# Routed expert blocks of two sizes: 128 rows, and 64 rows as pairs of column tiles

## The chip, the core and the metric

The kernel runs on one core of a Trainium2 chip. Its engines work side by side, each with its own stream of instructions and joined by semaphores: TensorE (PE in the profile; PEld are its weight loads), VectorE (DVE), ScalarE (ACT), GpSimd (POOL) and SyncE (SP), which here only issues DMAs. The metric is the device time of one execution in microseconds (us), taken as the median of several runs; lower is better.

## The reference, cut to what matters

576 tokens (16 images of 36 patches) of 256 channels go through four layers, each a token mixer and an expert stage, all in float32. Three of the expert stages are routed: a token is worked on only by the experts it chose. The first stage (ffn0) has 8 experts with a hidden width of 1024 and top 1; the other two (ffn2 and ffn3) a hidden width of 704, a gated unit and top 2, of 8 and of 7 experts, beside a shared expert that works on all tokens.

```python
# ffn0: top 1 of 8
h = jax.nn.silu(jnp.einsum('btd,df->btf', xn, W1[e]) + b1[e])
ye = jnp.einsum('btf,fd->btd', h, W2[e]) + b2[e]
out = jnp.where((top1_idx == e)[..., None], ye, out)
...
# ffn2: top 2 of 8 (ffn3: top 2 of 7, weights normed)
def _swiglu(t, a, b, c):
    return jax.nn.silu(t @ a) * (t @ c) @ b
for e in range(E):
    y = y + comb[:, e:e + 1] * _swiglu(xt, w1[e], w2[e], w3[e])
return y + _swiglu(x, sw1, sw2, sw3)
```

## The kernel before, in words

**Blocks.** A routed stage gathers its tokens by expert. `places` (VectorE) counts the tokens of each expert, gives every chosen token a row in the DRAM buffer `x_slots` (`posu`, ready with `pos_ready`) and writes the expert of each block into the table `eid` (`eid_ready`). GpSimd scatters the tokens to their rows. The buffer is cut into blocks of `SB` = 128 rows that belong to one expert each: 12 in ffn0, 16 in ffn2, 15 in ffn3 (`NBLK`), enough for any routing. Blocks are always worked on in full. Their results go to `y_slots`; GpSimd gathers them back by token (`L1412`) and VectorE adds them up (`collect`). The last `LASTS` blocks of a stage (1, 2 and 0) skip that way: PE multiplies their result with a matrix of places (`place_transposes`, `joined`). In ffn0 the rows of blocks 0 and 1 come by a product with a one-hot selection on PE (`x_chosen`, with `chosen_rows` on VectorE) instead of by DMA.

**A block on PE.** Up and down run in two halves (x = 0, 1) of the hidden width. The up product keeps a weight tile of 128x128 and streams the block's 128 rows; the down product keeps 128 rows of hidden values and streams 256 output channels. An instruction on float32 runs as two passes, so the trace counts twice what the listings below count. For block b PE's order is up(b, 0), down(b-1, 1), the transposes of the rows of block b+1 (`x_transposes`, `L547`), up(b, 1), down(b, 0). ScalarE does the activation, copies the result to `y_s` (`y_copy`) and the transposed rows to `xbT` (`x_copy`); in ffn2 and ffn3 VectorE multiplies gate and up.

**Weights.** All weights of the block's expert are loaded for every block, into one of two buffers `wbuf[b % 2]`, in two halves (1152 and 1024 KB in ffn2 and ffn3, twice 1026 in ffn0). SP does it in order: behind down(b, 0) the x rows of block b+2 and half 0 of its weights, then the result of block b, which waits for its copy, and behind down(b, 1) half 1:

```python
sp.wait_ge(sem("downd"), 2 * b + (2 * at + 1))
rows_in(b + 2, p)
half(e, p, 0)
rows_out(b, p)
sp.wait_ge(sem("downd"), 2 * b + (2 * at + 2))
half(e, p, 1)
```

`begin` loads the first two blocks' weights before the places are known. Blocks 0 and 1 of ffn0 have their weights in `wsh` and `wx0` since the start of the kernel; these two tiles later hold the shared experts of ffn2 and ffn3.

Of the kernel before, what the change touches and what calls it, by code (L numbers as in the profile page):

```python
# [52 lines left out]
SB = 128  # L53
NBLK = {"ffn0": (T + E * (SB - 1)) // SB, "ffn2": (2 * T + E * (SB - 1)) // SB, "ffn3": (2 * T + (E - 1) * (SB - 1)) // SB}
MAXB = max(NBLK.values())
NEXP = {"ffn0": E, "ffn2": E, "ffn3": E - 1}
LASTS = {"ffn0": 1, "ffn2": 2, "ffn3": 0}


def block_of(name, e):  # L60
    first = NEXP[name] - LASTS[name]
    return e if e < first else NBLK[name] - NEXP[name] + e
# [39 lines left out]
def tower(nc, patches, w_tok, w_rnn, w_moe0, b2_moe0, w_in, w_x, w_dt, w_out, w_l1, be2_l1, w_up, w_gates, w_down,  # L102
# [3 lines left out]
    with ctx:  # L106
# [87 lines left out]
        def part(at, *shape):  # L194
# [3 lines left out]
            if len(shape) == 1:  # L198
# [18 lines left out]
        wfirst = [wsh, wx0]  # L217
        wshared = {"ffn2": wsh, "ffn3": wx0}

        tab = {n: (tri[0:1, 5, 2 * MAXB * i:2 * MAXB * i + MAXB], tri[0:1, 5, 2 * MAXB * i + MAXB:2 * MAXB * (i + 1)],  # L220
                   tri[:, 6, 2 * E * i:2 * E * i + E], tri[:, 6, 2 * E * i + E:2 * E * (i + 1)]) for i, n in enumerate(NBLK)}
# [7 lines left out]
        nblk = sb("nblk", [TT, 3, E])  # L229
        wgt = sb("wgt", [TT, 2, NT])  # L230
        eid_f = sb("eid_f", [1, MAXB, E])
        eid_s = sb("eid_s", [1, MAXB])
# [71 lines left out]
        UNSENT = [NBLK[n] - 1 - i for n in NBLK for i in range(LASTS[n])]  # L304
        STAGE = {"ffn0": 0, "ffn2": 1, "ffn3": 2}
        BLK0, USE0 = {}, {}
        n_, u_ = 0, [0, 0]
        for name in STAGE:
            BLK0[name], USE0[name] = n_, tuple(u_)
            n_ += NBLK[name]  # L310
            u_ = [u_[0] + (NBLK[name] + 1) // 2, u_[1] + NBLK[name] // 2]
        ALLB, ALLU = n_, u_
        SHN = {"ffn2": 0, "ffn3": 2 * CS}
        SCAT = [NT, 3 * NT, 5 * NT]

        def weights_of(name, b, p):
            return wfirst[b] if name == "ffn0" and isinstance(b, int) and b < 2 else wbuf[p]

        def over_blocks(eng, nb, emit):

            emit(0, 0, 0)
            with eng.Fori(0, (nb - 1) // 2) as i:
                emit(2 * i + 1, i, 1)
                emit(2 * i + 2, i + 1, 0)
            if nb % 2 == 0:
                emit(nb - 1, (nb - 1) // 2, 1)
# [12 lines left out]
        def _(sp):  # L339
# [20 lines left out]
            for e in range(2):  # L360
                load(wfirst[e][:, 0:sum(HLEN["ffn0"])], w_moe0[e], f"e{e}")
# [4 lines left out]
            sp.wait_ge(sem("pool_const"), 2)  # L366
            for b in range(MAXB):
                sp.dma_start(x_slots[SB * b:SB * (b + 1), :], zrow[:, :]).then_inc(sem("slots_zero"), 16)
            for b in UNSENT:
                sp.dma_start(y_slots[SB * b:SB * (b + 1), :], zrow[:, :]).then_inc(sem("slots_zero"), 16)  # L370

            def expert_blocks(name, w):
# [13 lines left out]
                def rows_in(b, p):  # L386
                    sp.dma_start(xslot[p], x_slots[bass.ds(SB * b, SB), :]).then_inc(sem(f"x{p}"), 16)

                def rows_out(b, p):
                    sp.wait_ge(sem("y_sb"), b + (at + 1 + 2))  # L390
                    sp.dma_start(y_slots[bass.ds(SB * b, SB), :], y_s[p]).then_inc(sem(f"y{p}"), 16)

                def emit(b, hb, p, last=False):
                    if not last:
                        e = expert_of(b + 2)
                        sp.wait_ge(sem("downd"), 2 * b + (2 * at + 1))
                        rows_in(b + 2, p)
                        half(e, p, 0)
                    rows_out(b, p)
                    if not last:  # L400
                        sp.wait_ge(sem("downd"), 2 * b + (2 * at + 2))
                        half(e, p, 1)

                b0 = 2 if name in ONE_HOT else 0

                def begin():
                    for p in range(2):
                        for x in range(2):
                            half(b0 + p, p, x)

                def run():
# [4 lines left out]
                    for p in range(2):  # L416
                        rows_in(b0 + p, p)
                    for b in range(b0):
                        rows_out(b, b)
                    emit(b0, b0 // 2, 0)  # L420
                    with sp.Fori(b0 // 2, (nb - 3) // 2) as i:
                        emit(2 * i + 1, i, 1)
                        emit(2 * i + 2, i + 1, 0)
                    if nb % 2 == 0:
                        emit(nb - 3, (nb - 4) // 2, 1)
                    for b in range(nb - 2, nb - LASTS[name]):
                        emit(b, b // 2, b % 2, last=True)
                    for b in range(nb - LASTS[name], nb):
                        sp.wait_ge(sem("y_sb"), b + (at + 1 + 2))
                        sp.sem_inc(sem(f"y{b % 2}"), 16)  # L430
# [40 lines left out]
            begin()  # L471
            load(wx0[:, :], w_sh3, "sh3")
            run()
# [13 lines left out]
        def _(pe):  # L487
# [50 lines left out]
            def routed(name):  # L538
# [12 lines left out]
                def x_chosen(b):  # L551

                    pe.wait_ge(sem("one_hot"), 2 * ONE_HOT.index(name) + b + 1)
                    for d in range(KD):
                        for j in range(NT):
                            last = mm(PS[:, 7 - b, SB * d:SB * (d + 1)], tile(XH, j)[:, 128 * d:128 * (d + 1)],
                                      one_hot[b][0:TILE_N[j], j, :], j == 0, j == NT - 1)
# [1658 lines left out]
```

## Time and profile before

| | us |
|---|---|
| runs | 811.2, 812.35, 818.18 |
| median | 812.35 |
| the profiled execution | 809.84 |
| its span | 808.0 |
| PE busy, share of the span | 736.6, 91% |
| weight loads on PE busy | 575.7, 71% |
| VectorE, ScalarE, GpSimd busy | 350.1, 253.7, 133.4 |
| mean granted clock of PE | 0.995 of full speed |

The first pass of the routed blocks is at 99.07 us of the span in ffn0, at 476.63 in ffn2 and at 670.49 in ffn3. The granted clock has two levels, 2.4 GHz (1.00 in the rows) and 1.2 GHz (0.50). A busy share over the whole span mixes stages with different limits, so the stages are read one by one. In the timeline a row's first two numbers are its start and its length in us; neighbours of one line are joined into one row (x56 passes), and the bracket at its end is the idle time before it and what ended that.

### The profile page before, as it was taken

Reading aid. Unit: us, or ns where it says so; the run is one execution under the profiler, and the core shown is the slowest. Engines: PE = TensorE matmul, PEld = TensorE weight load, DVE = VectorE, ACT = ScalarE, POOL = GpSimd, SP = SyncE. Lnnn points to the kernel's source line nnn. Section 1 sums busy time; section 2 is a strip of 40 time slices with the busy share of each in tenths; the row PEclk is TensorE's granted clock in tenths of the full one; section 3 lists DMA queues with packets and bytes.
Section 4 is the critical chain, followed back from the end, with each engine's and each line's share of the span. In section 5 each row is a group of like instructions: output and inputs, shape, how many; then the busy total and the mean of one; then the engine's idle time right before and its main releaser. Section 6 shows DMA issues by size and latency. Waiting matters only on the chain.

```text
span 808.0 us, 13258 instructions
## 1 busy us (share of the span) xinstructions
PE 736.6 (91%) x4752; PEld 575.7 (71%) x4752; DVE 350.1 (43%) x992; ACT 253.7 (31%) x596; POOL 133.4 (17%) x100
## 2 busy tenths in 40 slices
PE   8988899999866598989988999999998999999996
PEld 6466598996533355765754679999985558999985
DVE  3227640003799966467668531111137632111113
ACT  1223244442633404462692222221221212222211
POOL 2000110002089910113050120000040040000004
PEclk9999999999999999999999999999999999999999
DMA  8950017994545320000001719989860514998953
GB/s 316 386 215 1 8 50 247 316 331 168 174 138 153 87 118 0 1 2 0 1 1 45 307 59 313 323 311 322 294 216 3 220 60 141 320 326 310 337 190 95
DMA packets 39414, 139.46 MB, mean 173 GB/s; under 512 B 5712, under 2 KB 20368, under 8 KB 27984
## 3 DMA queue, kind: packets, MB, share of 16 engines
q1 hardware_dynamic: 37136, 133.06, 46.9%
q0 software_dynamic: 2240, 5.90, 2.3%
q8 instruction: 23, 0.38, 0.2%
q14 instruction: 15, 0.12, 0.0%
HBM read 127.58 MB, written 11.35 MB: 172 GB/s over the span
## 4 chain that ended last, share of the span: by engine, by line
PE 60%; DVE 15%; issue 9%; DMA 6%; ACT 4%; POOL 4%; SPq 0%; DVEq 0%; POOLq 0%; ACTq 0%
PE PS L489 57%; DVE arena L1901 4%; DMA arena<-x_slots 2%; DMA arena<-bc_scratch 1%; POOL arena L1412 1%; PE PS L547 1%; POOL arena L1425 1%; DMA arena<-w_moe 1%; PE PS L512 1%; DVE stats L1493 1%; ACT arena L1181 1%; DVE stats L1486 1%; POOL arena L1438 1%; DVE arena L2026 1%; DMA arena<-y_slots,posu 1%
## 5 line engine op out<-in xcount | busy, mean ns | idle before, releaser
L489 PE MATMUL PS<-arena 128*128 128x128 f32 (+2 forms) x2454 | 367.4, 309 | 10.9 <-DVE arena L2029 3.1
L489 PEld LDWEIGHTS PS<-arena 128*128 128x128 f32 x2454 | 325.4, 191 | 40.5 <-issue 8.4
L1694 DVE TENSOR_TENSOR arena<-arena,PS 128x384 f32<-128x384 f32 (+1 forms) x62 | 30.2, 488 | 199.2 <-ACT arena L1106 199.2
L489 PE MATMUL PS<-warm 128*128 128x512 bf16 (+2 forms) x441 | 98.3, 357 | 5.0 <-DVE rs L1477 3.7
L1106 ACT ACTIVATE arena<-PS 128x384 f32<-128x384 f32 x62 | 30.4, 490 | 162.9 <-PE PS L489 162.9
L1412 POOL DMA_INDIRECT arena<-y_slots,posu x25 | 23.8, 953 | 337.1 <-DMA y_slots<-arena 330.4
L489 PEld LDWEIGHTS PS<-warm 128*128 128x128 bf16 (+1 forms) x441 | 39.4, 101 | 46.5 <-DVE rs L1477 6.9
L1425 POOL TENSOR_TENSOR arena<-arena 128x1152 f32<-128x1152 f32 x16 | 56.3, 3522 | 34.3 <-DVE arena L1901 34.3
L489 PE MATMUL PS<-arena,ident 128*128 128x512 f32 (+1 forms) x128 | 38.0, 440 | 22.3 <-POOL arena L1425 22.3
L1399 POOL DMA_INDIRECT x_slots<-XH,posu x25 | 24.2, 967 | 170.6 <-DVE posu L1646 163.9
L1706 DVE SCALAR_TENSOR_TENSOR H<-arena,wgt,H 128x256 f32<-128x256 f32 (+1 forms) x25 | 12.0, 481 | 87.3 <-DMA arena<-y_slots,posu 86.9
L489 PEld LDWEIGHTS PS<-arena,ident 128*128 128x128 f32 x128 | 20.5, 190 | 40.1 <-POOL arena L1425 24.8
L1901 DVE TENSOR_TENSOR_SCAN arena<-PS,arena 128x576 f32<-128x576 f32 x32 | 41.6, 1340 | 0.1
L1241 ACT ACTIVATE PS<-arena 128x560 f32<-128x560 f32 x32 | 23.3, 731 | 36.3 <-DVE arena L1901 36.3
L1054 ACT ACTIVATE dev<-rs 128x5 f32<-128x5 f32 x19 | 4.1, 216 | 94.6 <-DVE rs L1477 94.6
L1111 ACT ACTIVATE arena<-PS,arena 128x128 f32<-128x128 f32 x80 | 22.8, 368 | 33.4 <-PE PS L489 33.4
L1119 ACT ACTIVATE arena<-PS 128x256 f32<-128x256 f32 x43 | 16.5, 383 | 40.6 <-PE PS L489 40.6
L489 PE MATMUL PS<-arena,wrnn_s 128*64 128x64 f32 x560 | 24.0, 228 | 3.9
L489 PEld LDWEIGHTS PS<-arena,wrnn_s 128*64 128x64 f32 x560 | 19.2, 138 | 11.7 <-ACT arena L1181 11.2
L1433 POOL TENSOR_TENSOR arena<-arena,rowv 128x512 f32<-128x512 f32 (+1 forms) x12 | 13.6, 1159 | 78.1 <-ACT arena L1288 78.1
L489 PE MATMUL PS<-XT,wx 128*128 128x384 f32 (+1 forms) x96 | 25.3, 409 | 0.5 <-ACT arena L1119 0.5
L1893 DVE TENSOR_TENSOR arena<-arena 128x1152 f32<-128x1152 f32 x16 | 21.7, 1358 | 1.4 <-DMA arena<-bc_scratch 0.7
(286 smaller groups left out, 840.6 us busy)
## 6 DMA issues: line engine op xcount, KB each, us to landing
arena<-w_moe SPq DMA_DIRECT2D x31, 1152.0 KB, 5.6
arena<-w_moe SPq DMA_DIRECT2D x31, 1024.0 KB, 5.4
arena<-w_moe SPq DMA_DIRECT2D x20, 1026.0 KB, 5.3
arena<-bc_scratch SPq DMA_DIRECT2D x32, 288.0 KB, 3.9
arena<-x_slots SPq DMA_DIRECT2D x41, 128.0 KB, 2.8
y_slots<-arena SPq DMA_DIRECT2D x40, 128.0 KB, 1.9
wx<-w_sh SPq DMA_DIRECT2D x1, 2176.0 KB, 16.3
wsh<-w_moe SPq DMA_DIRECT2D x1, 2052.0 KB, 15.3
```

The source lines that it names most:

```text
L489: return nc.tensor.matmul(out_, l, r, start=start, stop=stop, skip_group_check=True)
L1106: nc.scalar.activation(sg_s[x][:, 0:3 * SB], PS[:, 2 * x, 0:3 * SB], ACT.Silu)\
L1111: last = nc.scalar.activation(hid_b[x][:, SB * c:SB * (c + 1)], PS[:, 2 * x, SB * c:SB * (c + 1)], ACT.Silu, bias=weights_of(name, b, p)[: ...
L1119: nc.scalar.activation(y_s[p], PS[:, 4 + p, 0:D], ACT.Copy).then_inc(sem("y_sb"), 1)
L1241: nc.scalar.activation(inner(dA[d]), inner(dl[:, d, :]), ACT.Exp, scale=A_s[:, d, bass.ds(n, 1)])\
L1399: pool.indirect_dma_start(x_slots, bass.IndirectOffsetOnAxis(ap=posu[0:TILE_N[j], k, j:j + 1], axis=0), tile(XH, j), None).then_inc(sem("s ...
L1412: pool.indirect_dma_start(Yg[0:TILE_N[j], k, j * D:(j + 1) * D], None, y_slots[0:SB * NBLK[name], :], bass.IndirectOffsetOnAxis(ap=posu[0: ...
L1425: nc.gpsimd.tensor_tensor(hC[:, n % 2, :, :], hs_[:, n % 2, :, :], bcC[:, n:n + 1, :].to_broadcast([128, KD, T]), ALU.mult)\
L1433: nc.gpsimd.tensor_tensor(u, u, row("g2", D, e)[0:TILE_N[j], None, :].to_broadcast([TILE_N[j], n, D]), ALU.mult)\
L1694: ins = v.tensor_tensor(hid_b[x][:, 0:full], sg_s[x][:, 0:full], PS[:, 2 * x + 1, 0:full], ALU.mult)
L1893: v.tensor_tensor(dBx[:, n % 2, :, :], dx[:, :, :], bcB[:, n:n + 1, :].to_broadcast([128, KD, T]), ALU.mult)\
L1901: v.tensor_tensor_scan(hs_[:, n % 2, d], dA[d], dBx[:, n % 2, d], 0.0, ALU.mult, ALU.add)\
```

## The change

Blocks come in two sizes: P blocks of 128 rows as before, and S blocks of 64 (`HB`). `KINDS` says which block of a stage is which: 9 S and 4 P in ffn0, 8 S and 9 P in ffn2, 8 S and 8 P in ffn3, 13, 17 and 16 blocks in all. A product of an S block is cut into two tiles of 64 output columns of the array, which are given one after the other: up as 64x64 pairs (each with half of the weight tile), down as 64x128 pairs (each with half of the output channels). `places` now cuts the rows of an expert into halves of 64; the first two or three blocks of a stage are S blocks of fixed experts (`FIXED_S`), then pairs of halves go to P blocks and an odd half to an S block. The positions are finished before the table of experts, and before the shared product that stood between the two. One block is joined on PE in ffn0 and in ffn2, none in ffn3 (`LASTS`; two in ffn2 before).

Some weights are held: block 0 of ffn0 in `wsh`, and the last block of ffn0 and of ffn2 in `wx0`, loaded ahead of the stage; so the load of the shared expert of ffn3 moves from before the routed blocks of ffn2 to behind them. Each engine runs four blocks written out, a loop over an S and a P block (2, 5 and 5 turns) and the rest written out; SP's blocks are all written out.

```diff
+SB, HB = 128, 64
+HEAD = 4
+TURNS = {"ffn0": 2, "ffn2": 5, "ffn3": 5}
+KINDS = {"ffn0": "SSSP" + "SP" * 2 + "SSSS" + "P", "ffn2": "SSPP" + "SP" * 5 + "SP" + "P", "ffn3": "SSPP" + "SP" * 5 + "SP"}
+FIXED_S = {"ffn0": 3, "ffn2": 2, "ffn3": 2}
+LASTS = {"ffn0": 1, "ffn2": 1, "ffn3": 0}
+NBLK = {n: len(k) for n, k in KINDS.items()}
-LASTS = {"ffn0": 1, "ffn2": 2, "ffn3": 0}
...
+        def held(name, b):
+            if isinstance(b, int):
+                if name == "ffn0" and b == 0:
+                    return wsh, "ld_e0", 16
+                if b >= NBLK[name] - LASTS[name]:
+                    return wx0, "ld_e1", 16 * (1 + STAGE[name])
+            return None
...
+            for b in range(HEAD):
+                one(b)
+            with eng.Fori(HEAD // 2, HEAD // 2 + TURNS[name]) as i:
+                emit(2 * i, i, 0, "S", "P", "P")
+                emit(2 * i + 1, i, 1, "P", "S", "S")
+            for b in range(HEAD + 2 * TURNS[name], NBLK[name]):
+                one(b)
...
                 def begin():
-                    for p in range(2):
+                    for b in ((1, 2) if name in ONE_HOT else (0, 1)):
                         for x in range(2):
-                            half(b0 + p, p, x)
+                            half(b, b % 2, x)
...
+                    for b in range(nb):
+                        n = b + 2
+                        loads = b0 // 2 <= b and n < sent
+                        if loads:
+                            e = expert_of(n)
+                        if loads or b0 <= b < nb - 2:
+                            sp.wait_ge(sem("downd"), 2 * b + (2 * at + 1))
+                        if b0 <= b < nb - 2:
+                            rows_in(n)
+                        if loads:
+                            half(e, b % 2, 0)
+                        if b < sent:
+                            rows_out(b)
+                        else:
+                            sp.wait_ge(sem("y_sb"), b + (at + 1 + 2))
+                            sp.sem_inc(sem(f"y{b % 2}"), 16)
+                        if loads:
+                            sp.wait_ge(sem("downd"), 2 * b + (2 * at + 2))
+                            half(e, b % 2, 1)
...
             begin()
+            load(wx0[:, :], w_moe2[E - 1], "e1")
+            run()
             load(wx0[:, :], w_sh3, "sh3")
-            run()
...
+                            if kind == "P":
+                                last = mm(PS[:, 2 * x + v_, at_:at_ + SB], w_[:, o_:o_ + 128], xbT[p][:, k, :],
+                                          k == 0, k == KD - 1)
+                            else:
+                                for c in range(2):
+                                    last = mm(PS[64 * c:64 * (c + 1), 2 * x + v_, at_:at_ + HB],
+                                              w_[:, o_ + 64 * c:o_ + 64 * (c + 1)], xbT[p][:, k, 0:HB], k == 0, k == KD - 1)
...
+                        if kind == "P":
+                            last = mm(PS[:, 4 + p, 0:D], hid_b[x][:, SB * c:SB * (c + 1)], wd[:, D * c:D * (c + 1)], start, stop)
+                        else:
+                            for h in range(2):
+                                last = mm(PS[64 * h:64 * (h + 1), 4 + p, 128 * h:128 * (h + 1)], hid_b[x][:, SB * c:SB * c + HB],
+                                          wd[:, D * c + 128 * h:D * c + 128 * (h + 1)], start, stop)
...
+                    if kind == "P":
+                        last = nc.scalar.activation(y_s[p], PS[:, 4 + p, 0:D], ACT.Copy)
+                    else:
+                        for h in range(2):
+                            last = nc.scalar.activation(y_s[p][0:HB, 128 * h:128 * (h + 1)],
+                                                        PS[64 * h:64 * (h + 1), 4 + p, 128 * h:128 * (h + 1)], ACT.Copy)
```

On PE, the loop over blocks of ffn2 held two blocks of the same shape. The listing below is one of them in the kernel before (a PE instruction with its output and inputs, the columns of the kept tile and the columns streamed, and how many in a row; an ISA row is a wait).

```order
L489 MATMUL PS<-arena 128x128 x12
L585 ISA
L489 MATMUL PS<-arena 128x256 x3
L545 ISA
L547 MATMUL PS<-ident,arena 128x128 x2
L489 MATMUL PS<-arena 128x128 x10
L585 ISA
L489 MATMUL PS<-arena 128x256 x3
```

The same loop of PE in the changed kernel holds an S and a P block; these rows begin with the up half 0 of the S block and end with the S block's down half 1 inside the P block.

```order
L558 MATMUL PS<-arena 64x64 x24
L661 ISA
L558 MATMUL PS<-arena 128x256 x3
L614 REGISTER_ALU
L616 MATMUL PS<-ident,arena 128x128 x2
L558 MATMUL PS<-arena 64x64 x20
L661 ISA
L558 MATMUL PS<-arena 64x128 x6
L638 REGISTER_ALU
L558 MATMUL PS<-arena 128x128 x12
L661 REGISTER_ALU
L558 MATMUL PS<-arena 64x128 x6
```

The products of the two blocks interleave as before, so full tiles and column tiles alternate, three changes each way in a turn of the loop.

On SP, the loads ahead of the routed blocks of ffn2 ended in the kernel before with the shared expert of ffn3.

```order
L384 DMA arena<-w_moe2 128x2304
L384 DMA arena<-w_moe2 128x2048
L384 DMA arena<-w_moe2 128x2304
L384 DMA arena<-w_moe2 128x2048
L341 DMA wx0<-w_sh3 128x4352
L387 DMA arena<-x_slots 128x256 x2
```

Now an expert of ffn2 stands there, and at the end of the routed blocks of ffn2 SP's rows, with the last two stored results, are these.

```order
L458 DMA arena<-x_slots 128x256
L463 DMA y_slots<-arena 64x256
L463 DMA y_slots<-arena 128x256
L408 DMA wx0<-w_sh3 128x4352
L451 DMA arena<-w_moe3 128x2304
```

The shared expert of ffn3 is loaded behind the last stored result of ffn2, and ahead of the first weights of ffn3.

## Rows read from the trace of the kernel before

**Rows 1.** Windows: length, busy PE, PEld, DVE, ACT, POOL, clock, DMA share, GB/s

```profile
131.00:181.00 50.00, 49.22 (x343) 45.86 (x343) 0.00 (x0) 21.22 (x73) 0.00 (x0) 1.00 0.92 323
443.00:456.00 13.00, 12.46 (x69) 8.08 (x68) 7.08 (x42) 4.87 (x8) 0.00 (x0) 1.00 1.00 425
495.00:585.00 90.00, 88.67 (x664) 83.71 (x663) 13.92 (x33) 19.39 (x47) 0.00 (x0) 1.00 0.91 315
680.00:776.00 96.00, 95.92 (x721) 91.17 (x720) 15.74 (x37) 20.79 (x51) 0.00 (x0) 1.00 0.90 322
```

**Rows 2.** Chain of waits in ffn3 and in ffn0

```profile
681.13 0.22 PE PS L547 x2
681.35 7.51 PE PS L489 x56
...
142.96 7.03 PE PS L489 x48
```

**Rows 3.** Column tiles: timeline row, a group, a group of 60 to 72

```profile
40.39 0.68 PE L489 MATMUL PS<-arena,wrnn_s 128*64 128x64 f32 x16
...
L489 PE MATMUL PS<-arena 128*64 128x128 f32 x24 | 1.5, 277 | 0.0
...
L489 PEld LDWEIGHTS PS<-wrnn_s,arena 128*64 128x64 f32 x8 | 0.4, 136 | 0.3 <-issue 0.3
```

**Rows 4.** Timeline of SP and PE in ffn2's loop

```profile
506.65 0.34 SPq L387 DMA_DIRECT2D arena<-x_slots  x1
507.32 0.33 SPq L384 DMA_DIRECT2D arena<-w_moe  x1
...
510.28 0.38 PE L547 MATMUL PS<-ident,arena 128*128 128x128 f32 x2
```

**Rows 5.** DMA issues of ffn0, ffn2, ffn3: KB, median us to landing

```profile
arena<-w_moe SPq DMA_DIRECT2D x16, 1026.0 KB, 5.2
arena<-x_slots SPq DMA_DIRECT2D x8, 128.0 KB, 2.7
...
arena<-w_moe SPq DMA_DIRECT2D x13, 1152.0 KB, 5.8
...
arena<-w_moe SPq DMA_DIRECT2D x13, 1152.0 KB, 5.4
```

**Rows 6.** Timeline, first pass and last stored y but one of ffn3

```profile
670.49 2.92 PE L489 MATMUL PS<-arena 128*128 128x128 f32 x24 [0.56 <-ACT arena L1095]
...
782.29 0.35 SPq L391 DMA_DIRECT2D y_slots<-arena  x1
```

**Rows 7.** Timeline, ffn2 from its first pass to its end

```profile
476.63 2.92 PE L489 MATMUL PS<-arena 128*128 128x128 f32 x24 [0.56 <-ACT arena L1095]
...
590.16 0.35 SPq L391 DMA_DIRECT2D y_slots<-arena  x1
...
606.48 0.69 DVE L1720 TENSOR_TENSOR H<-H,PS 128x512 f32<-128x512 f32 x1 [1.38 <-PE PS L489]
...
611.96 0.17 DVE L1487 BATCH_NORM_AGGREGATE mv<-stats 64x2 f32<-64x6 f32 x1
```

**Rows 8.** Timeline of ffn0: positions, x rows, first load, last y

```profile
97.50 0.17 DVE L1646 CAST posu<-pos 128x5 uint32<-128x5 f32 x1
...
105.61 0.81 SPq L387 DMA_DIRECT2D arena<-x_slots  x2
...
123.47 0.36 SPq L384 DMA_DIRECT2D arena<-w_moe  x1
...
186.67 0.35 SPq L391 DMA_DIRECT2D y_slots<-arena  x1
```

**Rows 9.** Timeline of VectorE in ffn2's placement

```profile
457.61 0.55 DVE L1675 TENSOR_TENSOR arena<-arena,PS 128x384 f32<-128x384 f32 x1 [0.37 <-ACT arena L1155]
```

**Rows 10.** Windows where the clock falls

```profile
320.00:322.00 2.00, 1.10 (x8) 0.84 (x8) 1.97 (x5) 2.00 (x6) 0.00 (x0) 1.00 0.00 0
...
324.00:326.00 2.00, 2.00 (x6) 1.54 (x5) 0.00 (x0) 0.33 (x2) 0.00 (x0) 0.50 0.03 8
```

More of the change, by code:

```diff
@@ L50, with free_blocks, slot_of, enough @@
 NEG = -3.0e38
-SB = 128
-NBLK = {"ffn0": (T + E * (SB - 1)) // SB, "ffn2": (2 * T + E * (SB - 1)) // SB, "ffn3": (2 * T + (E - 1) * (SB - 1)) // SB}
-MAXB = max(NBLK.values())
-NEXP = {"ffn0": E, "ffn2": E, "ffn3": E - 1}
-LASTS = {"ffn0": 1, "ffn2": 2, "ffn3": 0}
-def block_of(name, e):
-    first = NEXP[name] - LASTS[name]
-    return e if e < first else NBLK[name] - NEXP[name] + e
+SB, HB = 128, 64
+NEXP = {"ffn0": E, "ffn2": E, "ffn3": E - 1}
+CHOICES = {"ffn0": 1, "ffn2": 2, "ffn3": 2}
+HEAD = 4
[4 more added lines that the diff above has]
+NBLK = {n: len(k) for n, k in KINDS.items()}
+MAXB = max(NBLK.values())
+def free_blocks(name, kind):
+    return [b for b in range(FIXED_S[name], NBLK[name] - LASTS[name]) if KINDS[name][b] == kind]
+NP = {n: len(free_blocks(n, "P")) for n in NBLK}
+NS_ = {n: len(free_blocks(n, "S")) for n in NBLK}
+def slot_of(name, b):
+    if b < FIXED_S[name]:
+        return SB * NP[name] + HB * (NS_[name] + b)
+    if b >= NBLK[name] - LASTS[name]:
+        return SB * NP[name] + HB * (NS_[name] + FIXED_S[name]) + SB * (b - NBLK[name] + LASTS[name])
+    at = free_blocks(name, KINDS[name][b]).index(b)
+    return SB * at if KINDS[name][b] == "P" else SB * NP[name] + HB * at
+def enough(name):
+    rows, ne, p, s = CHOICES[name] * T, NEXP[name], NP[name], NS_[name]
+    for small in range(LASTS[name] + 1):
+        halves = (rows - small + (ne - small) * (HB - 1)) // HB - FIXED_S[name] - 2 * (LASTS[name] - small)
+        for odd in range(ne - small + 1):
+            pairs = (halves - odd) // 2
+            if pairs >= 0 and (odd + 2 * max(pairs - p, 0) > s + max(p - pairs, 0)):
+                return False
+    return True
+assert all(enough(n) for n in NBLK)
+SLOTS = {n: SB * NP[n] + HB * (NS_[n] + FIXED_S[n]) + SB * LASTS[n] for n in NBLK}
+XROWS = max(SLOTS.values())
+assert XROWS % SB == 0
 ONE_HOT = ("ffn0",)
@@ L310, in tower @@
             n_ += NBLK[name]
             u_ = [u_[0] + (NBLK[name] + 1) // 2, u_[1] + NBLK[name] // 2]
-        ALLB, ALLU = n_, u_
+            for b in range(int(name == "ffn0"), NBLK[name] - LASTS[name]):
+                w_[b % 2] += 1
+        ALLB = n_
         SHN = {"ffn2": 0, "ffn3": 2 * CS}
         SCAT = [NT, 3 * NT, 5 * NT]
-        def weights_of(name, b, p):
[L317 to L326, printed above, removed]
+        def held(name, b):
+            if isinstance(b, int):
+                if name == "ffn0" and b == 0:
+                    return wsh, "ld_e0", 16
+                if b >= NBLK[name] - LASTS[name]:
+                    return wx0, "ld_e1", 16 * (1 + STAGE[name])
+            return None
@@ L415, in run @@
                     sp.wait_ge(sem("scattered"), 16 * SCAT[s])
[L416 to L430, printed above, removed]
+                    for b in range(b0, b0 + 2):
+                        rows_in(b)
+                    for b in range(nb):
[17 more added lines that the diff above has]
+                            half(e, b % 2, 1)
                 return begin, run
@@ L1005, in _ @@
             shared("ffn2", [128] * CS, ranked=True)
-            for i in range(2):
-                place_transposes("ffn2", NBLK["ffn2"] - 2 + i, 2 * (1 - i))
+            place_transposes("ffn2", NBLK["ffn2"] - 1, 2)
             idle_products(8)
-            pe.wait_ge(sem("placeT"), LASTS["ffn0"] + 2)
+            pe.wait_ge(sem("placeT"), LASTS["ffn0"] + LASTS["ffn2"])
             routed("ffn2")
@@ L1355, in _ @@
             shared("ffn2", CS)
-            for i in range(2):
-                place_copies("ffn2", NBLK["ffn2"] - 2 + i, 2 * (1 - i))
+            place_copies("ffn2", NBLK["ffn2"] - 1, 2)
             routed("ffn2")
@@ L1688, in routed, with emit @@
                 link(v.memset(hid_b[1][64:128, part_chunk:3 * SB], 0.0))
-                def emit(b, hb, p):
+                def emit(b, hb, p, kind, before, after):
+                    n_ = SB if kind == "P" else HB
                     for x in range(2):
```

314 lines of the change are left out of this document (172 added, 142 removed).

## The prediction, made before the changed kernel ran

> **What bounds the kernel now.** I read the busy time by stage first. In the routed loops of the three stages TensorE (PE) is busy 98 to 100% of the time at a granted clock of 1.00, while the DMA engines are busy 90 to 92% and move 315 to 323 GB/s; elsewhere the same engines carry 425 GB/s at a share of 1.00 [rows 1]. So PE sets the pace, and the weight loads come next, close behind. The chain of waits agrees: in ffn3 it is PE alone, two transposes (0.22 us) and then 7.51 us of 56 passes, block after block, a period of 7.72; in ffn0 0.22 + 7.03 = 7.25 [rows 2]. A change that makes PE's blocks shorter is therefore paid only until the loads become the end that comes last.
>
> From those rows a pass costs 0.110 us at 128 columns and 0.221 at 256 (44 and 12 of them make 7.5). A P block of ffn2 and ffn3 is up half 0 2.65, up half 1 2.21, and 1.33 for each half of down; in ffn0 each half costs 1.77.
>
> **What an S block costs.** The nearest rows are the recurrent steps at the start of the kernel, the only pairs of column tiles there are. A step of 16 passes of 64 columns takes 0.68 us, of which the last pass is 0.23 [rows 3], so (0.68 - 0.23) / 7 = 0.064 us a pair at most; half of the full pass is 0.055. I take 0.06. For the shape of down (two tiles of 128 columns) 24 passes are 1.5 us busy [rows 3], 0.125 a pair with their ends, and half of 0.221 is 0.111, which I take. An S block is then 1.44 + 1.20 + 2 x 0.67 + 0.22 = 4.2 us in ffn2 and ffn3 (7.72 for P), and 0.96, 0.96, 0.89, 0.89, 0.22 = 3.9 in ffn0 (7.25). All S blocks of a stage get the whole weights of an expert, as a P block does: what is saved is PE time, not bytes.
>
> A switch between full passes and column tiles may cost something: at such a place 8 weight loads have 0.3 us of idle time before them [rows 3]; the other end is nothing. I take 0.15 each, six for a pair of an S and a P block, two of them on the chain of loads below. The Trainium skill, TensorEngine Tiling (Array Packing), section Tiling Modes, says that a change of tiling mode drains TensorE, which the 0.3 us fits; at 0.3 in place of 0.15 the twelve pairs of ffn2 and ffn3 would cost 3.6 us more.
>
> **The loop that takes PE's place.** In ffn2 and ffn3 PE needs 4.2 + 7.7 + 0.9 = 12.8 us for an S and a P (now 15.44 for two blocks), and nothing else must be faster for it. But the two weight buffers alternate: a P block's buffer is free only behind the previous P's down. SP then issues the x rows, then half 0. In the rows, down ends 3.98 us (2.65 + 1.33) ahead of the next transposes at 510.28, at 506.30; the x rows are issued at 506.65, the half at 507.32 [rows 4]: 0.35 + 0.6. The half lands L later, PE starts 0.1 after it, and up 2.65, S's down 0.67, transposes 0.22, up 2.21, down 1.33 and two switches (0.3) close the loop: T = 0.35 + 0.6 + L + 0.1 + 7.4 = 8.4 + L. In the trace the first halves of 1152 KB land after a median of 5.4 us in ffn3 and 5.8 in ffn2 [rows 5]. That gives T = 13.8 and 14.2 for a pair, above PE's 12.8, below the 15.44 of now. So a pair saves 1.2 to 1.6 us rather than the 2.6 that PE alone would give. The bytes (4.75 MB a pair) would take 11.2 us at 425 GB/s, and pass at 343 here, so the rate doesn't bind if 425 can be had; that they already make the engines busy 0.90 of 15.44 = 13.9 us is the upper end, the same as T.
>
> **ffn3** (16 blocks, 15 before). Block 0 (S) takes 3.8, then block 2 (the first P that waits for its load) starts at 3.8 + 0.95 + 5.4 + 0.1 = 10.2 and is at its first down's end at 17.6; block 3 (P) adds 7.7; six pairs of 13.8 follow: the last block's down half 0 ends 108.2 after the stage's first pass. Now: first pass at 670.49, y of block 13 issued at 782.29 [rows 6], its last block's first down 2.75 later (2.21 + 1.33 - the 0.8 from down to that issue), at +114.5. **-6.3.** Each us on L is 7 us (six pairs and the head).
>
> **ffn2** (17 blocks, 16 before). The same with 5.8: 25.7 + 6 x 14.2 = 111.0, and the y of block 15 is issued after up half 0 and down half 1 of block 16 (2.65 + 1.33 + 0.8): +115.8. Now the y of block 13 is issued at 590.16, 113.5 after 476.63 [rows 7], because two blocks aren't gathered but joined on PE; of these one is left. The gathers start behind the last y that is stored. The row at 606.48 shows VectorE waiting 1.38 us for PE there, so the gathered rows had been added 606.48 - 1.38 - 590.16 = 14.9 after that y; 5.65 later (611.96 + 0.17 - 606.48) the stage is through [rows 7]. Behind the change nothing of PE is left to wait for at that point (its last block ends some 6 us after that y), so the end is 115.8 + 14.9 + 5.6 = 136.3, against 135.5 now. The stage gives back at its tail what the loop won: **+0.8.** The load of w_sh3, issued just behind that y, goes beside the gathers: its 2.2 MB are 5 us at 425 GB/s beside 12 us of gathers: 0 to 1.5 us as an estimate, I take **+0.7**.
>
> **ffn0** (13 blocks, 12 before; nine weight loads in the run, for blocks 3 to 11). Places are ready later: some four more dependent VectorE steps, each like the last one (0.17) [rows 8] and under 0.3 with its gap, 0 to 1.5 us, I take 1. The x rows that are issued at 105.61 now go out at 106.6, arrive 2.7 later (median) [rows 5, 8], and transposes, copy, up and down of block 1 end at 112; then the first load of the run goes out, where it goes out at 123.47 now. The loads are nearly all there is from then on: three P blocks one after the other on one buffer take 0.95 + 5.2 + 0.1, then up, S's down, transposes, up and down (6.4) and 0.3: 13 us each, and the four S blocks behind them ask for 2.2 MB each in about 5.1, which is the full 425 GB/s. I charge 20.4 MB at 350 GB/s (a little above the 343 of the pair in ffn3): 58.5, and 2.2 for the last half to land (5.2 less its own 3.0): 172.7. Up, down half 0, up of block 12, down half 1, switches and the copy (5.8) bring the last stored y to 178.5; now 186.67 [rows 8]. The five gathers behind it are as now. **-8.2.** The chain without any shortage of bytes gives 176.3 (-10.4), the 323 GB/s of now [rows 1] 183.1 (-3.6).
>
> At nothing I cost the zeroing on GpSimd and the fewer zero stores (before the stages, beside the recurrent steps), and the unrolled loop on SP (the same issues). ScalarE and VectorE have shorter operations on S blocks, and are 22 and 15% busy in ffn2's loop [rows 1]. In ffn2 and ffn3 the positions are on the way to block 0 too (scatters, then x rows); the added steps are paid by the shared product that now comes behind them, 0.55 with 0.37 of waiting for ScalarE in front [rows 9]. If it doesn't pay, a stage loses the 1 us of ffn0.
>
> **Sum.** -6.3 + 0.8 + 0.7 - 8.2 = -13.0. The profiled execution took 809.84 us (span 808.0), so 796.8; that execution is 2.5 below the median of the runs, 812.35, and against the median it is **799**. What a measurement of this kernel can tell from no change is about 1%, 8.1 us.
>
> **Rivals.** (1) *The loads come faster.* With L at ffn0's 5.2 [rows 5] in both stages: -1.4 and -4.2, and ffn0 at its chain: -2.2: 791; with free switches 788. For it: a half is issued when the one before has nearly landed. (2) *The loads take it all, and the kernel is slower.* The place is half 0 of the P blocks. If with more bytes per us a half lands 1.2 later (6.6 and 7.0), T is 15.0 and 15.4, the loop wins nothing for one more block and the lost hiding in ffn2: 14 x 1.2 = +16.8, and ffn0 at 323 GB/s +4.6: 799 + 21.4 = 820. It decides from L = 6.3 and 6.7, where 14 x 0.94 has eaten the 13. For it: the DMA share of 0.90 to 0.92; half a MB at 323 rather than 425 GB/s is 0.9 us of a half. Against: a P's half 0 follows more than 5 us behind the S's last half, and 425 is seen. (3) *The clock falls in ffn0.* Block 1's selection waits for VectorE behind the longer places, and PE, with half as long passes for block 0, idles some 2 to 3 us in front of it (six or seven steps of up to 0.3, and 1 us less of passes over them). The one place where the clock falls has PE busy 1.10 of 2 us at 1.00 and 0.50 four us later [rows 10]. Passes at half speed around blocks 0 and 1 cost 2 to 4 us, in part hidden by the x rows: 802. (4) *The pairs don't run beside each other*, so that an S costs PE what a P costs. Then a pair takes 15.44 + 0.9, ffn3 gains a block (+11), ffn2 the same and its hiding (+16), ffn0 a block (+6): 845. A page speaks for it: the Trainium skill, TensorE: Matmul & The Clock Gate, Part 3, The mechanism, says that a weight load goes beside passes in flight only where the row group differs, and these pairs share theirs. The measurement decides: the steps' 0.064 us a pair [rows 3] is with a weight load for every pass.
>
> **How the numbers follow.** Forecast 0.58, (1) 0.12, (2) 0.14, (3) 0.12, (4) 0.04. The forecast with its bounds (switches 0 to 0.3, L +-0.4, ffn0 -10.4 to -3.6) spans 791 to 808. The range goes from (1)'s end, 788, to 814, the forecast's upper bounds met together and the near part of (2); beyond it lie (4), most of (2) and a little below, 0.19. Faster than 804.2: four fifths of the forecast, (1), two thirds of (3): 0.61. Slower than 820.4: (4) and over half of (2): 0.12. The rest is 0.27.
>
> **What would show it.** In the loops of ffn2 and ffn3 PE's idle time should be some 1 to 1.5 us a pair, in front of a P block's up half 0, released by the DMA of w_moe; a pair 13.8 to 14.2 us; S up halves 1.4 and 1.2. If PE's share there stays over 97%, (4) or dear switches hold; if a pair is over 15, (2). The last stored y should be issued 116 after ffn2's first pass and the end come 20 to 21 later. In ffn0 the first load of the run should go out near 112 and the last stored y near 178. The forecast is wrong above all if L moves, at 14 us for each us.

## The result and the profile after

The changed kernel takes 827.46 us (median of 10 runs, 824.14 to 829.78), the kernel before 813.6 in as many runs beside it: 1.0166 times the time, 95% interval 1.0133 to 1.0198. It is slower, where 799 was forecast, and outside the range of 788 to 814. The profiled execution has a span of 827.9 us against 808.0, 19.9 more. By stage, from the anchors of [rows 6 to 8] and those that answer to them:

| us | before | after | forecast for the difference | measured |
|---|---|---|---|---|
| ffn0, to its last statistics (200.9, 204.9 of the span) | | | -8.2 | +3.9 |
| ffn2, first pass to last statistics | 135.5 | 146.1 | +1.5 | +10.6 |
| ffn3, first pass to the first store of `out` | 133.3 | 139.0 | -6.3 | +5.7 |

The rest of the span moved by -0.3. The two anchors of before that [rows 6 to 8] do not have are the end of ffn0 and the first store of `out`:

```profile
200.75 0.17 DVE L1487 BATCH_NORM_AGGREGATE mv<-stats 64x2 f32<-64x6 f32 x1
...
803.78 2.37 SPq L482 DMA_DIRECT2D out<-H  x5
```

The anchors of after, from its timeline (ffn0's end, ffn2's first pass, its last stored y and end, ffn3's first pass, the store of `out`):

```profile
204.69 0.17 DVE L1565 BATCH_NORM_AGGREGATE mv<-stats 64x2 f32<-64x6 f32 x1
...
479.44 1.62 PE L558 MATMUL PS<-arena 128*64 128x64 f32 x48 [0.46 <-ACT arena L1170]
...
602.87 0.34 SPq L463 DMA_DIRECT2D y_slots<-arena  x1
...
625.39 0.17 DVE L1565 BATCH_NORM_AGGREGATE mv<-stats 64x2 f32<-64x6 f32 x1
...
684.71 1.62 PE L558 MATMUL PS<-arena 128*64 128x64 f32 x48 [0.46 <-ACT arena L1170]
...
823.72 0.82 SPq L551 DMA_DIRECT2D out<-H  x2
```

PE did what the sum said: up half 0 of an S block is 1.62 us with its last pass, 1.44 was forecast without. But PE no longer sets the pace. The windows of the two loops (columns as in [rows 1]) have it busy 87 to 89% of the time, and the DMA engines move no more than before:

```profile
495.00:590.00 95.00, 84.10 (x1054) 73.87 (x1054) 13.49 (x38) 19.66 (x55) 0.00 (x0) 0.98 0.90 314
705.00:795.00 90.00, 78.09 (x1009) 68.29 (x1007) 12.78 (x36) 18.78 (x53) 0.00 (x0) 0.98 0.89 317
```

The chain of waits in ffn3 shows what does. In [rows 2] it was PE alone; now it goes from PE into the x rows, block after block, and now and then into a half 0 of weights (the last line is that of a P block):

```profile
707.21 3.54 PE PS L558 x26
710.75 0.02 issue
710.77 3.56 DMA arena<-x_slots
714.33 0.04 issue
714.37 0.44 PE PS L616 x2
714.81 2.00 PE PS L558 x52
716.81 0.02 issue
716.82 4.75 DMA arena<-x_slots
721.57 0.04 issue
721.62 0.44 PE PS L616 x2
...
757.73 6.55 DMA arena<-w_moe
```

From 684 to 800 us the two kinds have like shares of this chain, 23.2% for x rows and 23.7% for weights. So have PE's waits over the whole kernel (us in total, times, longest), where the kernel before had 1.4 us for x rows and 1.2 for weights:

```profile
PE PS L558 <- DMA arena<-w_moe: 23.1, 20, 2.6
PE PS L616 <- DMA arena<-x_slots: 22.7, 23, 2.6
```

The 3.54 us are up half 1 and down half 0 of a P block, the 2.00 those of an S block. Behind each, SP asks for the rows of the block after the next; they land 3.6 and 4.8 us later, and only then come that block's transposes, in the middle of the block between. The loop has a price of its own: for a pair 3.54 + 2.00, two transposes of 0.44, the two landings and 0.12 of gaps. With 3.56 and 4.75 that is 14.85; the P blocks' half 0 is issued every 15.5 us there (711.28 to 788.76, five pairs), against 13.8 forecast. The DMA issues of 705 to 785 us (KB, median us to landing) show the x rows of S blocks later than before ([rows 5]: 2.7), and the first halves too (5.4):

```profile
arena<-w_moe SPq DMA_DIRECT2D x10, 1152.0 KB, 7.0
...
arena<-x_slots SPq DMA_DIRECT2D x5, 128.0 KB, 3.4
arena<-x_slots SPq DMA_DIRECT2D x5, 64.0 KB, 4.8
```

An S block's rows are half as many bytes and land last. They go out sooner behind a weight half than the others do: 1.2 to 2.8 us after the issue of a P block's half 1, a transfer of 1024 KB, where a P block's rows go out 2.6 to 3.7 us after an S block's half 1, and the kernel before had 2.5 to 3.6 in ffn2. That the half in front holds them up fits this, but no run changed that order alone. In SP's timeline one of them goes out 1.27 us behind:

```profile
745.63 0.33 SPq L451 DMA_DIRECT2D arena<-w_moe  x1
746.90 0.46 SPq L458 DMA_DIRECT2D arena<-x_slots  x1
747.56 1.14 SPq L451 DMA_DIRECT2D arena<-w_moe  x1
```

### The profile page after: what moved, and what is told of

Its sections match the earlier page's. It is cut to its first block, busy times and chain, and to the rows that moved or that the text cites. A ratio compares the mean times of both kernels' runs of the same rounds, so it can differ in the third digit from the quotient of the medians.

```text
span 827.9 us, 16024 instructions
## 1 busy us (share of the span) xinstructions
PE 699.1 (84%) x6271; PEld 523.7 (63%) x6271; DVE 351.4 (42%) x1032; ACT 254.5 (31%) x638; POOL 133.6 (16%) x102
## 4 chain that ended last, share of the span: by engine, by line
PE 40%; DMA 22%; DVE 16%; issue 10%; POOL 5%; ACT 4%; SPq 1%; DVEq 0%; POOLq 0%; ACTq 0%
PE PS L558 37%; DMA arena<-x_slots 13%; DMA arena<-w_moe 5%; DVE arena L2002 4%; PE PS L616 2%; DMA arena<-y_slots,posu 2%; POOL x_slots L1477 2%; POOL arena L1490 1%; PE PS L581 1%; DVE stats L1571 1%; ACT arena L1258 1%; DMA y_slots<-arena 1%; DVE stats L1564 1%; POOL arena L1516 1%; DMA arena<-w_tok 1%
## 5 line engine op out<-in xcount | busy, mean ns | idle before, releaser
L558 PE MATMUL PS<-arena 128*64 128x64 f32 (+4 forms) x3828 | 316.6, 267 | 33.6 <-DMA arena<-w_moe 23.1
L558 PEld LDWEIGHTS PS<-arena 128*64 128x64 f32 (+1 forms) x3828 | 269.9, 158 | 71.9 <-issue 31.3
L1794 DVE TENSOR_TENSOR arena<-arena,PS 128x384 f32<-128x384 f32 (+1 forms) x66 | 26.8, 407 | 210.8 <-ACT arena L1182 210.7
L558 PE MATMUL PS<-warm 128*128 128x512 bf16 (+2 forms) x441 | 100.7, 363 | 17.7 <-DVE rs L1555 16.4
L1182 ACT ACTIVATE arena<-PS 128x384 f32<-128x384 f32 (+1 forms) x66 | 27.2, 413 | 160.4 <-PE PS L558 160.4
L558 PEld LDWEIGHTS PS<-arena,ident 128*128 128x128 f32 x128 | 20.5, 190 | 39.3 <-POOL arena L1503 24.0
L616 PE MATMUL PS<-ident,arena 128*128 128x128 f32 x88 | 18.8, 295 | 22.7 <-DMA arena<-x_slots 22.7
L1187 ACT ACTIVATE arena<-PS,arena 128x64 f32<-128x64 f32 (+1 forms) x88 | 21.7, 329 | 31.2 <-PE PS L558 31.2
L616 PEld LDWEIGHTS PS<-ident,arena 128*128 128x128 f32 x88 | 9.4, 141 | 33.1 <-DMA arena<-x_slots 30.4
L558 PE MATMUL PS<-arena,wx 128*128 128x128 f32 (+2 forms) x124 | 23.4, 332 | 3.0 <-DVE arena L1774 3.0
```

The lines of the kernel that those rows point to most:

```text
L558: return nc.tensor.matmul(out_, l, r, start=start, stop=stop, skip_group_check=True)
L616: last = nc.tensor.transpose(PS[:, 7 - p, SB * d:SB * (d + 1)], xslot[p][:, 128 * d:128 * (d + 1)], ident[:, :])
L1182: nc.scalar.activation(firsts(sg_s[x][:, 0:3 * SB], n_), firsts(PS[:, 2 * x, 0:3 * SB], n_), ACT.Silu)\
L1187: last = nc.scalar.activation(hid_b[x][:, SB * c:SB * c + n_], PS[:, 2 * x, SB * c:SB * c + n_], ACT.Silu, bias=weights_of(name, b, p)[:, ...
L1794: ins = v.tensor_tensor(firsts(hid_b[x][:, 0:full], n_), firsts(sg_s[x][:, 0:full], n_), firsts(PS[:, 2 * x + 1, 0:full], n_), ALU.mult)
```

## The experiments

Theory A, made from that trace: two loops through DMAs end last, the x rows (above) and half 0 of the P blocks (the forecast's T). Theory B: column tiles, changes of tiling or the clock make PE's own work dear. Theory C: the DMA engines can't carry more bytes per us. Each run's ratio is to the kernel before on the same chip.

| run | us | ratio, 95% interval |
|---|---|---|
| changed kernel | 827.46 | 1.0166 (1.0133 to 1.0198) |
| x rows one block earlier (e1) | 817.58 | 1.0065 (1.0035 to 1.0095) |
| half the bytes (e2) | 790.78 | 0.9727 (0.9677 to 0.9778) |
| S blocks on full passes (e3) | 861.13 | 1.0601 (1.054 to 1.0663) |
| three buffers, x rows earlier (e4) | 790.95 | 0.9745 (0.9693 to 0.9798) |
| loops written out (e5) | 826.26 | 1.015 (1.0102 to 1.0198) |
| three buffers, x rows late (e6) | 824.11 | 1.0123 (1.0063 to 1.0183) |
| e4 with w_sh3 behind the gathers (e7) | 786.41 | 0.9673 (0.9629 to 0.9717) |
| e7 with idle products (e8) | 787.08 | 0.9678 (0.9633 to 0.9722) |
| e7 with an earlier third load (e9) | 787.04 | 0.9636 (0.9577 to 0.9696) |
| e1 with w_sh3 behind the gathers (e10) | 812.77 | 0.9958 (0.9916 to 1.0) |
| kernel before, half the bytes (e11) | 806.62 | 0.9886 (0.9825 to 0.9946) |
| changed kernel, idle products in the waits (e12) | 824.62 | 1.0167 (1.011 to 1.0224) |

**e1.** The buffer of a block's x rows is free as soon as down half 0 of the block before it is through, since its transposes stand ahead of that on PE.

```diff
-                        if b0 <= b < nb - 2:
+                        if b == b0:
                             rows_in(n)
+                        if b0 <= b < nb - 3:
+                            rows_in(n + 1)
```

> The rows of a block are read from x_slots one block earlier; nothing else changes. Theory A (the chain through a P block's weight loads ends last; a pair is 8.4 + L + a wait for the x rows in the middle of the P block, which the trace after shows as 1.1 to 1.4 us, behind the weight halves queued ahead of them): the wait goes, a pair falls from 15.5 to about 14.6, 12 pairs and the P blocks of ffn0 give 8 to 14 us, 813 to 819. Theory B (the column tiles and the changes of tiling, or the clock with them, make PE's own work dear): within 3 us of the changed kernel. Theory C (the DMA engines cannot carry more bytes per us than now): within 3 us as well.

10 us faster than the changed kernel, as A had it. PE's waits for x rows fall from 22.7 to 3.9 us over the kernel, and those for weights grow from 23.1 to 35.9. In ffn3's loop PE waits for no x rows any more, and a pair takes 14.05 us, from the stored y of two blocks of a kind (13.9 to 14.3 in the four pairs from 725.74 to 782.00; the one before them, with a half 0 that landed after 7.5 us, took 15.95):

```profile
754.08 0.33 SPq L463 DMA_DIRECT2D y_slots<-arena  x1
...
768.13 0.33 SPq L463 DMA_DIRECT2D y_slots<-arena  x1
```

The forecast's 13.8 for the loop through half 0 is right once the other loop is gone. The rows do not land sooner everywhere (the DMA issues there: 4.6 us for 128 KB); they are only asked for in time.

**e2.** Half the columns of every weight half that is loaded in the run.

```diff
-                def half(e, p, x):
+                def half(e, p, x, part=1):
-                    n_ = HLEN[name][x]
+                    n_ = HLEN[name][x] // part
...
-                            half(e, b % 2, 0)
+                            half(e, b % 2, 0, 2)
...
```

> The weight loads of the run bring only the first half of the columns of each half, so the products of those blocks use stale weights; all passes stay. Theory A and theory C: the half lands about 1.5 us sooner and half the bytes pass, PE ends last at 13 us a pair, 785 to 800. Theory B: PE's own work is the limit, over 815.

790.78: theory B falls, since all passes are still there. It doesn't tell A from C.

**e3.** S blocks without column tiles.

```diff
-                                for c in range(2):
-                                    last = mm(PS[64 * c:64 * (c + 1), 2 * x + v_, at_:at_ + HB],
-                                              w_[:, o_ + 64 * c:o_ + 64 * (c + 1)], xbT[p][:, k, 0:HB], k == 0, k == KD - 1)
+                                last = mm(PS[:, 2 * x + v_, at_:at_ + HB], w_[:, o_:o_ + 128], xbT[p][:, k, 0:HB],
+                                          k == 0, k == KD - 1)
...
```

The down product and the copy of its result are turned back in the same way.

> S blocks on full passes: up keeps the 128x128 weight tile and streams 64 columns, down keeps 64 hidden columns and streams 256; no column tiles and no change of tiling in the routed blocks. Theory A: up costs the same, each down half of an S block 0.67 us more, one of them on the chain of a pair: 0 to 10 us slower than the changed kernel, 827 to 837. Theory B: at least 8 us faster, under 819. Theory C: the same as the changed kernel within 3.

861.13, far above what any theory had. A full pass that streams 64 columns is hardly cheaper than one that streams 128: by shape, from 705 to 795 us, 264 of the one are busy for 31.0 us (0.117 each) and 220 of the other for 26.6 (0.121).

```profile
L558 PE MATMUL PS<-arena 128*128 128x64 f32 x264 | 31.0, 273 | 0.5 <-ACT arena L1167 0.5
L558 PE MATMUL PS<-arena 128*128 128x128 f32 x220 | 26.6, 277 | 0.0
...
743.34 8.10 PE L558 MATMUL PS<-arena 128*128 128x64 f32 x56
751.82 0.44 PE L616 MATMUL PS<-ident,arena 128*128 128x128 f32 x2 [0.38 <-DMA arena<-x_slots]
752.10 7.67 PE L558 MATMUL PS<-arena 128*128 128x128 f32 x56
```

The timeline's rows of 56 passes mix two blocks: each holds up half 1 and both halves of down of one block, and up half 0 of the next. So 8.10 and 7.67 are not the prices of an S and of a P block, but the two together are no shorter than two P blocks.

So the column tiles do bring what the forecast took them to bring, and the run is a second verdict against B. It is also near to what rival (4) would have looked like: PE busy 98% and one more block a stage. The 16 us above the 845 of (4) were not traced.

**e4.** A third weight buffer, `wsh`, which is free during the routed blocks; a block's weights are asked for three blocks ahead, and the x rows as in e1. The loops are written out, since the buffers turn by three.

```diff
-            return held(name, b)[0] if held(name, b) else wbuf[p]
+            return held(name, b)[0] if held(name, b) else (*wbuf, wsh)[LOADN[name, b][0]]
...
                         n = b + 2
-                        loads = b0 // 2 <= b and n < sent
+                        loads = n + 1 < sent
...
-                            half(e, b % 2, 0)
+                            half(e, n + 1, 0)
...
```

> A third weight buffer (the tile of the shared expert of ffn2, free during the routed blocks) and the x rows one block earlier; weights are loaded three blocks ahead, the loops of PE, ScalarE and VectorE are written out. The same products and the same bytes. Theory A: the wait for a P block's half 0 is hidden, PE ends last, 12.9 to 13.5 us a pair: 785 to 800. Theory B: over 815. Theory C: the bytes still take 15 us a pair, over 815, and PE waits for w_moe as often as before.

790.95, with all bytes: C falls as the cause, though this kernel's own loads come near that end (376 GB/s at a share of 1.00 between 155 and 165 us). The chain of waits in ffn3 is PE alone again, and a pair is 0.22 + 5.65 + 0.37 + 6.57 = 12.8 us, the forecast's sum of PE's work with its six changes of tiling:

```profile
715.17 0.22 PE PS L623 x2
715.39 5.66 PE PS L565 x88
721.04 0.37 PE PS L623 x2
721.41 6.57 PE PS L565 x80
727.98 0.22 PE PS L623 x2
```

ffn0 is 7.1 us shorter than before with it (last statistics at 193.63), ffn2 130.7 and ffn3 124.1 us long.

**e5.** The loops of e4 alone (`for b in range(HEAD, NBLK[name]): one(b)` in place of the loop).

> The changed kernel with the loops over blocks written out on PE, ScalarE and VectorE, as the kernel with three buffers has them; nothing else. Theory A (two waits of PE in the chain through a P block: x rows and half 0) and theory C (bytes): as the changed kernel, 824 to 831. If the turns of the loops were what cost time, under 815.

826.26: nothing of e4's gain is from there.

**e6.** e4 without the edit of e1.

> The kernel with three buffers, but with the x rows asked for as late as in the changed kernel. Theory A with the x rows as an end of their own: they queue behind up to four halves and land 6 us later, PE needs them 3.3 us after their buffer is free and now waits for them in every block, 2 to 3 us: over 810. If the wait for x rows were only a part of the wait for half 0 (the weights alone limit): within 4 us of the kernel with three buffers, 787 to 795.

824.11. The x rows are an end of their own: PE never waits for weights of the routed blocks, and the kernel is nearly where it was. Its waits for x rows over the kernel, and the chain in ffn3, which goes from PE into the x rows only:

```profile
PE PS L621 <- DMA arena<-x_slots: 39.4, 24, 5.9
...
713.89 3.54 DMA arena<-x_slots
717.44 0.04 issue
717.48 0.44 PE PS L621 x2
717.92 2.00 PE PS L563 x52
719.92 0.02 issue
719.93 4.41 DMA arena<-x_slots
```

My estimate of 6 us to land was too high; medians of 3.1 and 4.8 were enough. By stage, with the changed kernel, e1, e6 and e4 in this order, the last statistics of ffn0 are at 204.9, 204.1, 204.8 and 193.8 us; ffn2 is 146.1, 140.7, 147.1 and 130.7 us long, ffn3 139.0, 133.4, 132.6 and 124.1. One loop relieved alone gives 6.4 us at most in a stage, both together 11 to 15.4.

**e7 and e10.** In the trace after, `w_sh3` goes out at 608.08 beside the gathers, and VectorE waits 6.02 us for a gathered row. Here SP waits for the last gather first.

```diff
-            load(wx0[:, :], w_sh3, "sh3")
+            sp.wait_ge(sem(f"row1{NT - 1}"), 16)
+            load(wx0[:, :], w_sh3, "sh3")
```

> The kernel with three buffers, with w_sh3 loaded only when the last gather of ffn2 has landed. If that load holds up the gathers (rows of the trace after show VectorE waiting 6 us for one of them), the tail of ffn2 from the last stored y falls from about 22.8 to 20.5 us, and the time by 2: 787 to 790. If the gathers are just slow, the tail stays.

> The changed kernel with two buffers as it is, the x rows one block earlier and w_sh3 behind the gathers. Theory A: the wait for x rows and the tail of ffn2 go, the wait for half 0 stays, a pair is 13.9 us: 813 to 817, still not under the kernel before.

e7: from the last stored y to the last statistics 20.2 us, where after and e4 have 22.7 and the forecast had 20.5.

```profile
576.50 0.33 SPq L462 DMA_DIRECT2D y_slots<-arena  x1
...
596.53 0.17 DVE L1574 BATCH_NORM_AGGREGATE mv<-stats 64x2 f32<-64x6 f32 x1
```

e10, with two buffers, ends where the kernel before is (0.9916 to 1.0).

**e8 and e12.** Idle products, which nobody reads, in PE's waits: in e8 ahead of ffn0's second selection and behind ffn2, in e12 in the loops of the changed kernel (the edit shown).

```diff
+                    if kind == "P":
+                        idle_products(3, 0)
                     up(b, hb, p, 0, kind)
                     if before:
                         down(b - 1, 1 - p, 1, before)
+                        if after and kind == "P":
+                            idle_products(3, 6 + p)
```

> The one before, and PE is given products that nobody uses in two waits: 10 in ffn0 in front of the selection of block 1, 44 more behind ffn2. If the idle time there is what lets the clock fall to 0.50, the granted clock stays at 1.00 around 102 to 108 and behind ffn2, and 3 to 6 us go: 781 to 786. If not, the same time.

> The changed kernel, and PE is given three products that nobody uses (some 0.65 us) ahead of up half 0 of each P block and ahead of the transposes inside it, where the trace after shows PE waiting. In that trace the clock falls to 0.50 in five stretches of the loops, right behind such waits (at 124, 154, 530, 766 and 797 us), and P's up there takes 5.4 us instead of 3.75. If these falls cost about 2 us each: 815 to 820. If the loads hide them: 824 to 830; if the added products are in the way, more.

Both keep the clock where the products stand, and win nothing that can be told. For e8 this prices little: its clock is at 0.50 from 123 to 130 us, for longer than e7's from 124 to 128. In e12 the loops of ffn2 and ffn3 are at 1.00 throughout, and one stretch of ffn0 (175 to 180) is not. Its interval leaves room for some 5 us either way. After had these windows at the lower level, the second behind a wait of 2.03 us for half 0:

```profile
104.00:106.00 2.00, 2.00 (x38) 2.00 (x36) 1.89 (x9) 0.62 (x4) 1.05 (x2) 0.50 0.30 90
530.00:532.00 2.00, 2.00 (x11) 2.00 (x11) 0.00 (x0) 0.00 (x0) 0.00 (x0) 0.50 1.00 346
```

and e8 (first line) and e12 (second) have 1.00 there:

```profile
104.00:106.00 2.00, 2.00 (x62) 2.00 (x60) 1.90 (x9) 1.35 (x6) 1.42 (x2) 1.00 0.27 94
...
495.00:590.00 95.00, 90.02 (x1099) 76.13 (x1105) 13.46 (x38) 19.64 (x56) 0.00 (x0) 1.00 0.89 314
```

**e9.** The weights of block 2 as soon as the experts are known.

> The kernel with three buffers and the late w_sh3, with the weights of block 2 of ffn2 and ffn3 asked for as soon as the experts are known and the third buffer is free, not at the first pass. Theory A: the first P block of ffn3 no longer waits, its head falls by about 4 us, that of ffn2 by 2 to 3: 779 to 783. If the head is set by the scattered x rows: 785 to 788.

787.04, no gain that can be told from e7. ffn3's P block no longer waits for weights, but the stage is as long (122.7 us, e7 122.4); in ffn2 the stage is 2.3 shorter and its first pass comes 6 later behind ffn0's end. That SP's new wait stands ahead of block 0's x rows fits this, but it wasn't tried apart.

**e11.** e2's edit in the kernel before.

> The kernel before, with the weight loads of the loops of half their columns (stale weights in those blocks); all passes stay. If PE alone sets the pace there, as the prediction read it: within 3 us of the kernel before. If its loads were an end as well: 5 us or more faster.

806.62, some 1% below before, more than the 3 us that I gave it by the ratio, and 3.0 in the profiled span (805.0). The period of a block in ffn3 is the same 0.22 + 7.50. 2.0 of the 3.0 are won inside the blocks of ffn2 (first pass to last stored y 111.5 us, 113.5 before), where the kernel before, in the first two lines below, waits once for x rows and once for weights, and e11 does not. So the reading that PE alone set the pace was nearly, not wholly, right: both loops already touched PE there, and the first line is a sign of the loop that the forecast left out.

```profile
557.66 0.44 PE L547 MATMUL PS<-ident,arena 128*128 128x128 f32 x2 [0.61 <-DMA arena<-x_slots]
...
570.03 4.24 PE L489 MATMUL PS<-arena 128*128 128x128 f32 x30 [0.67 <-DMA arena<-w_moe]
...
686.20 0.22 PE PS L547 x2
686.42 7.50 PE PS L489 x56
```

## Why the prediction was wrong, step by step

**The step that failed** is the paragraph on the loop that takes PE's place. It went through all waits on a P block's half 0 and had x rows in it only as an issue of 0.35 + 0.6 ahead of the half. The x rows are a loop of their own, down half 0, issue, landing, transposes, up half 1, down half 0, once for every block. At [rows 5]'s landing of 2.7 that loop is hidden: in the kernel before by 1.2 us a pair (2 x (0.45 + 2.9 + 0.22 + 3.54) = 14.2 against 15.44, with the 2.9 that its trace has in 705 to 785), in the changed one it would be 2 x (0.45 + 2.7 + 0.44) + 5.54 = 12.7, just under PE's 12.8. The 0.45 is the forecast's 0.35 + 0.1; the chain of after has 0.06 in its place, which makes both sums 0.8 shorter. The change takes cover away: up half 0 and down half 1 in front of the transposes are 2.8 us behind a P block and 3.3 behind an S block (from the forecast's prices), no longer 4.0. And the rows that are asked for there land later, after 3.4 and 4.8. So PE waits for them, 4.6 us in all from 705 to 785, some 0.9 a pair. Its waits for weights there, 5.7 us or 1.1 a pair, are about what the forecast had. e1 takes 10 of the 28 us between forecast and measurement out, e6 puts 33 in on top of e4.

**The loop that I priced** was right as a sum: 14.05 in e1 for 13.8 forecast, with a landing of 5.5 to 5.9 for a P block's half 0 in four pairs and 5.4 forecast. In the changed kernel itself it was 5.7 to 7.2 us from the issue of such a half to the start of its up (six pairs, mean 6.5, where L + 0.1 made it 5.5), so L was too small there as well. That both loops are ends, and either alone keeps the kernel near or above the time before (e1 817.58, e6 824.11, both away 790.95), is what made the changed kernel slow.

**ffn0** was mis-sized by the same two loops. The first load of the run went out at 111.54, 112 was forecast; the last stored y followed at 189.3 (the second of the two in the row of 6.81 us at 182.97), 178.5 was forecast. The first halves into the P blocks' buffer went out every 16.8, 14.5 and 16.7 us instead of 13, halves landed after a median of 6.5 (5.2), and transposes waited up to 2.6 for x rows. e1 shortens ffn0 by only 0.8, e6 by 0.1, e4 by 11: here neither loop is worth anything without the other. How much of the miss is bytes and how much the chain stays open.

**The tail of ffn2**: the +0.7 for `w_sh3` measured 2.5 (e7 against e4). The two blocks' lost hiding was as forecast (20.2 for 20.5). The last stored y came at +123.4 instead of +115.8, from the loops.

**The sum's other terms** held: S blocks' passes (1.62 for 48 with the last one's 0.23), 0.15 for a change of tiling (e4's pair of 12.8, and its transposes of 0.37 beside an S block for 0.22), the added steps of the places (the x rows of ffn0 went out at 106.75, 106.6 forecast), ffn2's first pass, which came 1.1 earlier behind ffn0.

**Rivals.** (2), the slower end, named the loads and the place but took it for L alone; half 0 did land later (medians 6.6 and 7.0, the very figures of (2)), and by the forecast's own sum that adds its 16.8 us. But the reason that (2) gave, more bytes per us, is not borne out: e1 moved more of them (336 GB/s from 705 to 785, after 315), and in its four steady pairs a P block's half 0 landed sooner (5.5 to 5.9), though the median of all first halves stayed at 6.7. What made the halves late stays open. The 0.9 us that (2) set down for half a MB is that of a whole half of 1152 KB. (3) happened, in ffn0 and in five stretches of the loops, and e12 found no price of the stretches that can be told from nothing; that of the one at 104 stays open. (4) did not happen: e3 shows what it would have cost. The sentence of the Trainium skill behind it (TensorE: Matmul & The Clock Gate, Part 3, The mechanism) doesn't hold for these pairs: 48 passes with a load each in 1.62 us, where a load takes 138 ns on average (705 to 785), so 48 of them one behind the other would take 6.6.

## What to carry to other kernels

When the engine that sets the pace is made faster, every loop through a buffer becomes a candidate for the end, small transfers too: write down each loop (who frees the buffer, issue, landing, use) and price it at the new cover, not only the largest one. A small transfer issued close behind a large one can land late (64 KB after 4.8 us here); ask for it one buffer turn earlier where its buffer is free, which won 10 us here and cost nothing. With slack in both loops the change is worth 3% (0.9673, e7), and without it is a loss. The kernel before was not run with a third buffer; e11, with half the bytes, shows that its loads cost it some 1%, which might be had without the change.

## What the runs showed of the hardware that I had not expected

A float32 pass on the full array that streams 64 columns takes nearly as long as one with 128 (0.117 and 0.121 us, e3), while two column tiles of 64 share some 0.06 us a pair (24 pairs in 1.62 us with the last pass's end). 64 KB issued 1.2 to 2.8 us behind a 1024 KB transfer on one queue landed 4.8 us after their issue (median), against 2.9 for 128 KB before in the same stretch; whether the queue or the busy engines hold them up was not tried. PE's clock fell to 0.50 for 3 to 4 us behind single waits of 2 us (530 to 532), though not behind all of them: it stayed at 1.00 behind waits of 2.58 us (176 to 180) and 2.09 us (695 to 699). In e1, with PE busy 71 of the 80 us from 705 to 785 and no wait over 1.9, it stayed at 1.00.
